# Relational graph layer on one core: H of the last six weights by seven quarter products instead of eight, a relation later

### Which function is being tuned?

```python
def _L0_gnn_ref(input, heads, tails, rel, W_self, b_self, W_rel, b_rel):
    h_self = input @ W_self.T + b_self
    H_all = jnp.einsum('rod,nd->rno', W_rel, input) + b_rel[:, None, :]
    msg_to_heads = H_all[rel, tails]
    msg_to_tails = H_all[rel + R, heads]
    agg = jax.ops.segment_sum(msg_to_heads, heads, num_segments=N) \
        + jax.ops.segment_sum(msg_to_tails, tails, num_segments=N)
    return jax.nn.relu(h_self + agg)
x = _layernorm(x + _L0_gnn_ref(x, src, dst, edge_type_8, ...), axis=-1)
```

### Which lines change?

H of the first ten weights is made as before, in the first stage. For the last six the blocks 0 to 3 of x (512 rows) and the weight are seen as two by two quarters of 256 x 256, and the product of these 512 x 512 matrices is made of seven products of quarters (Winograd's form) instead of eight; block 4 (the "short" one) is made as before. Each quarter product is twelve matmuls of 256 columns, two row halves of six. The sums of quarters of x (s1 to s4) are made once, by GpSimd, from a second load of x into `acc`, the sums of quarters of W (t1 to t4) for each weight, by GpSimd in place in `wf`; ScalarE writes their high parts, VectorE (for x) and GpSimd (for W) their low parts. The products go one after another to bank 5, and VectorE adds them to the bias and to partial sums. The eight steps of one weight lie in one relation, at the places of `P2`. The six weights are made in relations 1 to 6 instead of 0 to 5, so their slots of H move (`LATE`, `SPARE`). Splitting the eleventh weight goes from the first stage to relation 0.

```diff
-W_SEEDED = 2 * G2
+W_SEEDED = SLOTS - 1
 W_POOL = SINGLES - W_SEEDED
...
-A_SLOTS = [1, 5, 9, 13, 17]
-P2 = [("a", A_SLOTS.index(s)) if s in A_SLOTS else ("h", (s - 10) // 2) if s >= 10 and s % 2 == 0 else None
-      for s in range(20)]
+PAIR = 2 * P
+X_SUMS = ["s1", "s3", "s2", "s4"]
+W_SUMS = ["t1", "t3", "t2", "t4"]
+W_NEED = ["t2", "t3", "t4", "t1"]
+STEPS = [("short", None), ("x11", "w11"), ("x12", "w21"), ("s2", "t2"), ("s3", "t3"), ("x22", "t4"), ("s1", "t1"),
+         ("s4", "w22")]
+FIRST_STEPS = [0, 1, 3, 6]
+WS = len(STEPS)
+MADE = SINGLES - SLOTS
+TAKEN = [0, 2, 5, 6, 7]
+SPARE = 1
+LATE = [0, 2, 3, 4, 5, 6]
+P2 = [("a", 0), ("h", 0), None, ("h", 1), ("a", 1), None, ("h", 2), None, ("h", 3), ("a", 2), ("h", 4), None,
+      ("a", 3), ("h", 5), None, ("h", 6), ("a", 4), None, ("h", 7), None]
...
@@ GpSimd
+            def w_sums(rnd, k, odd):
+                pool.wait_ge(w_lp, rnd * (W_POOL * KD) + (k * (2 * KD) + (odd * KD + KD + 1)))
+                gate(pool)
+                for i, (name, a, b) in enumerate((("t1", "w12", "w11"), ("t3", "w22", "w12"), ("t2", "w22", "t1"),
+                                                  ("t4", "w21", "t2"))):
+                    if i > 0:
+                        pool.wait_ge(t_sum, made_at(rnd, k, odd, 4, i))
+                        gate(pool)
+                    nc.gpsimd.tensor_tensor(w_q(odd, name), w_q(odd, a), w_q(odd, b), ALU.subtract).then_inc(t_sum, 1)
...
+            def relation(rnd, k, odd):
+                w_sums(rnd, k, odd)
+                late_low(rnd, k, odd, 0)
+                for i in range(4):
+                    low_t(rnd, k, odd, i)
+                late_low(rnd, k, odd, 1)
+                for i in range(2, 2 + KD):
+                    low_w(rnd, k * 2 + (odd + 1), 1 - odd, i - 2)
+                    if i < NB:
+                        late_low(rnd, k, odd, i)
...
@@ ScalarE
+                def relation(i, par, k, odd):
...
+                    unit(0)
+                    late_bias(rnd, k, odd)
+                    late_high(rnd, k, odd, 0)
+                    for j in range(4):
+                        t_high(rnd, k, odd, j)
+                    unit(1)
+                    late_high(rnd, k, odd, 1)
+                    next_w((0, 1))
+                    unit(2)
+                    next_w((2, 3))
+                    unit(3)
+                    late_high(rnd, k, odd, 2)
+                    late_high(rnd, k, odd, 3)
+                    unit(4)
+                    late_high(rnd, k, odd, 4)
...
@@ VectorE
+            def take_step(rnd, k, odd, j):
+                dve.wait_ge(g_mm, made_at(rnd, k, odd, WS, j + 1))
...
+                if j == 0:
+                    last = with_bias(dest, bias[:, odd, :], b_h2[:, :])
+                elif j == 1:
+                    with_bias(m_left, left)
+                    last = with_bias(m_right, right)
+                elif j == 2:
+                    last = with_bias(dest, left)
+                elif j == 3:
+                    last = with_sum(u2, m_right)
+                elif j == 4:
+                    last = with_sum(u3, m_right)
+                else:
+                    last = with_sum(dest, {5: m_left, 6: u3, 7: u2}[j])
+                last.then_inc(g_step, 1)
...
@@ TensorE
+                def h_step(k, odd, j):
+                    if j == 0:
+                        pe.wait_ge(w_lp, rnd * (W_POOL * KD) + (k * (2 * KD) + (odd * KD + KD + 1)))
+                    pe.wait_ge(g_step, made_at(rnd, k, odd, WS, j + 1))
+                    x_name, w_name = STEPS[j]
+                    if w_name in W_NEED:
+                        pe.wait_ge(t_lo, made_at(rnd, k, odd, 4, W_NEED.index(w_name) + 1))
...
+                    for m in range(2 if w_name else 1):
+                        for kk in range(2 if w_name else KD):
+                            for xh, wh in ((0, 0), (0, 1), (1, 0)):
+                                if w_name is None:
+                                    dest, x_part = b_h2[:, :], XT[:, kk, xh, (NB - 1) * P:NP]
+                                    w_part = whl[:, odd, wh, kk * D:(kk + 1) * D]
+                                else:
+                                    dest = b_h2[:, m * PAIR:(m + 1) * PAIR]
...
+                    last.then_inc(g_mm, 1)
...
-                with pe.Fori(0, 3) as k:
-                    relation(k * 2, k, k * 4, 0, True)
-                    relation(k * 2 + 1, k, (k * 4 + 2) % SLOTS, 1, True)
-                relation(R - 2, 3, 2, 0, False)
-                last_relation(4, 1)
+                relation(0, (0, 1), 0, first=True)
+                pe.wait_ge(h_t, rnd * SEEDED + SEEDED + NB)
+                gate(pe)
+                with pe.Fori(0, 2) as k:
+                    relation(k * 2 + 1, (k * 4 + 2, k * 4 + 3), 1, (k, 0))
+                    relation(k * 2 + 2, (k * 4 + 4, k * 4 + 5), 0, (k, 1))
+                relation(R - 3, LATE[0:2], 1, (2, 0))
+                relation(R - 2, LATE[2:4], 0, (2, 1), last_h=True)
+                last_relation(LATE[4:6], 1)
```

More of the change, by code:

```diff
@@ L173, in build, with w_q, t_part @@
         edges = sb("edges", [P, 2, COLS], f32)
-        ends_i = sb("ends_i", [ROWS, 3, ET], i32)
+        early = sb("early", [P, 3 * D], f32)
+        ends_i = early[0:ROWS, 0:3 * ET].bitcast(i32).rearrange("p (i n) -> p i n", i=3)
         si, di, ei = (ends_i[:, i, :] for i in range(3))
[L177 to L181, removed]
+        hb_i, ts_f, tmp_f, head0, tail0 = (early[0:ROWS, (3 + i) * ET:(4 + i) * ET] for i in range(5))
+        hb_i, head0 = hb_i.bitcast(i32), head0.bitcast(i32)
+        x_q = {"x11": acc[:, 0:2, 0:PAIR], "x12": acc[:, 2:4, 0:PAIR],
+               "x21": acc[:, 0:2, PAIR:D], "x22": acc[:, 2:4, PAIR:D]}
+        s_f = {"s1": x_q["x22"], "s3": x_q["x21"], "s2": x_q["x11"], "s4": x_q["x12"]}
+        s_hl = {"s1": acc[:, NB - 1, :].rearrange("p (k d) -> p k d", k=2)}
+        for name, left in zip(X_SUMS[1:], X_SUMS):
+            s_hl[name] = s_f[left]
+        s_hl = {name: place.bitcast(f16).rearrange("p k (h d) -> p k h d", h=2) for name, place in s_hl.items()}
+        m_left, m_right, u2 = (early[:, i * D:(i + 1) * D].rearrange("p (m d) -> p m d", m=2) for i in range(3))
+        u3 = s_f[X_SUMS[-1]]
+        def w_q(slot, name):
+            a, c = {"w11": (0, 0), "w12": (0, 1), "w21": (1, 0), "w22": (1, 1),
+                    "t1": (0, 0), "t3": (0, 1), "t2": (1, 1), "t4": (1, 0)}[name]
+            return wf[:, slot, a * 2 * D:(a + 1) * 2 * D].rearrange("p (k d) -> p k d", k=2)\
+                [:, :, c * PAIR:(c + 1) * PAIR]
+        t_hl = Hb[:, SPARE, :, :, :].rearrange("p m h d -> p (m h d)")[:, 0:4 * 2 * D]\
+            .rearrange("p (t h k d) -> p t h k d", t=4, h=2, k=2)
+        def t_part(name, part):
+            return t_hl[:, W_NEED.index(name), part, :, :]
+        t_pair = [t[:, i, :].rearrange("p (m d) -> p m d", m=2) for i in range(2)]
         code_i = sb("code_i", [ROWS, ET_R], i32)
@@ L243, in build @@
         h_hi = sem("h_hi")
-        h_lo = sem("h_lo")
+        x_again = sem("x_again")
+        s_sum = sem("s_sum")
+        s_hi = sem("s_hi")
+        s_lo = sem("s_lo")
+        t_sum = sem("t_sum")
+        t_hi = sem("t_hi")
+        t_lo = sem("t_lo")
+        g_mm = sem("g_mm")
+        g_step = sem("g_step")
+        late_hi = sem("late_hi")
+        late_lo = sem("late_lo")
         hot_done = sem("hot_done")
@@ L287, in build, with made_at, late_t, late_part @@
         block = ctx.enter_context(nc.Block())
+        def made_at(rnd, k, odd, per_single, plus):
+            return rnd * (MADE * per_single) + (k * (2 * per_single) + (odd * per_single + plus))
+        def late_t(odd, i):
+            place = (odd * NB + i) % 2
+            return t[:, place, :] if i == 0 else t_pair[place]
+        def late_part(k, odd, i, part):
+            slot = Hb[:, bass.ds(slot_of(k, odd), 1), :, part, :].rearrange("p a m d -> p (a m) d")
+            if i == 0:
+                return slot[:, NB - 1, :]
+            m, c = {1: (0, 0), 2: (1, 0), 3: (1, 1), 4: (0, 1)}[i]
+            return slot[:, 2 * m:2 * m + 2, c * PAIR:(c + 1) * PAIR]
         def gate(e):
@@ L336, in _, with relation @@
                 sp.dma_start(table_rows, zeros[:, :].bitcast(f32)).then_inc(table_clear, 16)
-                for s in range(2, W_SEEDED + 2):
+                for s in range(2, SLOTS + 2):
                     load_w_early(s)
-                for hb in range(NB - 1):
+                for hb in range(NB):
                     transpose(rnd * UPR + hb, hb, 0)
-                load_w_early(W_SEEDED + 2)
-                transpose(rnd * UPR + NB - 1, NB - 1, 0)
-                def relation(k, par, load):
+                sp.wait_ge(acc_in, rnd * NB + NB)
+                gate(sp)
+                sp.dma_start(acc[:, 0:KD, :], xt[:, :, 0:(NB - 1) * P]).then_inc(x_again, 16)
+                def relation(i, par, load=None):
                     for hb in range(NB):
```

(158 more changed lines are left out.)

129 lines of the change are left out of this document (69 added, 60 removed).

### What did one profiled run look like?

One profiled execution on the slowest core, in us unless ns is written; L12 is line 12 of the kernel. 1 busy time (PEld: TensorE's weight loads), 2 busy tenths in 40 slices (PEclk: granted clock), 3 DMA queues, 4 the chain that ended last, 5 costly groups with the idle time before them and its releaser, 6 DMA issues.

```text
span 442.0 us, 8122 instructions
## 1 busy us (share of the span) xinstructions
PE 433.3 (98%) x2294; PEld 218.3 (49%) x2294; DVE 266.6 (60%) x682; ACT 196.4 (44%) x421; POOL 153.7 (35%) x153
## 2 busy tenths in 40 slices
PE   8999999999999999999999999999999999999995
PEld 5445545555555454445544544544554454545444
DVE  4988889888989997245453335454444434443054
ACT  5477677776776563332233143133223213411333
POOL 5146676666762000342143035115205313420000
PEclk9999999999999999999999999999999999999999
DMA  7825232233123325113103201410420110192111
GB/s 276 298 56 115 95 122 37 108 98 120 46 101 103 118 46 141 30 41 122 35 16 108 56 15 39 125 30 23 125 41 18 39 30 15 39 129 48 31 45 72
DMA packets 37500, 34.80 MB, mean 79 GB/s; under 512 B 30319, under 2 KB 30700, under 8 KB 35422
## 3 DMA queue, kind: packets, MB, share of 16 engines
q1 hardware_dynamic: 32414, 29.62, 24.9%
q10 hardware_dynamic: 2592, 4.72, 3.7%
q0 software_dynamic: 2464, 0.11, 0.5%
HBM read 26.49 MB, written 1.38 MB: 63 GB/s over the span
## 4 chain that ended last, share of the span: by engine, by line
PE 88%; DVE 7%; issue 1%; DMA 1%; ACT 1%; SPq 1%; DVEq 0%; ACTq 0%
PE bank L981 42%; PE bank L1101 34%; PE bank L1128 5%; PE bank L1022 4%; PE bank L1045 2%; DVE oh L832 1%; DMA Hb<-in_xt_dram 1%; DVE oh L827 1%; DVE Hb L890 1%; PE bank L1053 1%; DVE whl L718 1%; SPq L308 0%; SPq L305 0%; DVE XT L705 0%; SPq L304 0%
## 5 line engine op out<-in xcount | busy, mean ns | idle before, releaser
L981 PE MATMUL bank<-whl,XT 128*128 128x512 f16 x960 | 224.4, 379 | 0.3 <-ACT bank L583 0.3
L1101 PE MATMUL bank<-Hb 128*128 (+1 forms) x700 | 161.8, 379 | 0.0
L981 PEld LDWEIGHTS bank<-whl,XT 128*128 128x128 f16 x960 | 91.6, 97 | 98.2 <-ACT bank L583 0.5
L1101 PEld LDWEIGHTS bank<-Hb 128*128 128x128 f16 x700 | 68.1, 98 | 74.2
L448 POOL DMA_INDIRECT table<-code_i,table_at x76 | 75.8, 997 | 44.1 <-issue 44.1
L827 DVE TENSOR_TENSOR oh<-iota,edges 128x768 f16<-128x768 f16 x40 | 38.2, 956 | 66.8 <-PE bank L1022 66.8
L414 POOL TENSOR_TENSOR Hb<-t,Hb 128x512 f32 x30 | 42.6, 1421 | 79.3 <-ACT Hb L560 79.3
L832 DVE TENSOR_SCALAR oh<-iota,edges 128x210 f16<-128x210 f16 x240 | 67.0, 348 | 0.0
L424 POOL TENSOR_TENSOR whl<-wf,whl 128x512 f16<-128x512 f32 x24 | 28.1, 1170 | 101.8 <-ACT whl L538 101.8
L560 ACT ACTIVATE Hb<-t 128x512 f32 x30 | 18.9, 630 | 93.7 <-DVE t L786 93.7
L786 DVE SCALAR_TENSOR_TENSOR t<-bias,bank 128x512 f32<-128x512 f32 x30 | 20.6, 686 | 61.0 <-PE bank L981 61.0
(11 more groups left out here) (93 smaller groups left out, 233.0 us busy)
## 6 DMA issues: line engine op xcount, KB each, us to landing
wf<-in_w_dram SPq DMA_DIRECT2D x16, 1024.0 KB
bias<-in_b_dram ACTq DMA_DIRECT2D x17, 256.0 KB, 3.2
table<-code_i,table_at POOLq DMA_INDIRECT x76
wf<-in_w_dram SPq DMA_DIRECT2D x2, 512.0 KB, 7.1
Hb<-in_x_dram SPq DMA_DIRECT2D x1, 1024.0 KB
out_dram<-Hb SPq DMA_DIRECT2D x4, 256.0 KB
Hb<-in_xt_dram SPq DMA_DIRECT2D x3, 320.0 KB, 5.3
wf<-in_w_self_dram SPq DMA_DIRECT2D x3, 256.0 KB, 5.6
```

What stands on the lines that cost most here:

```text
L981: last = nc.tensor.matmul(dest[:, :], XT[:, k, xh, m * P:(m + 1) * P], whl[:, wslot, wh, k * D:(k + 1) * D], start=(k, xh, wh) == mm[0] an ...
L1101: last = nc.tensor.matmul(bank[nb][:, :], lhs[:, kb, nb * P:(nb + 1) * P], Hb[:, ds(slot + d, 1), kb, hl, :].rearrange("p a d -> p (a d)") ...
```

### How fast was the old version?

| | |
|---|---|
| median time | 443.65 us |
| the profiled execution: its own time, its span | 444.05 us, 442.0 us |
| TensorE matmuls busy | 433.3 us, 98% of the span, x2294 |
| VectorE busy | 266.6 us, 60% |
| ScalarE busy | 196.4 us, 44% |
| GpSimd busy | 153.7 us, 35% |
| L981, products of H, 512 columns | x960, 224.4 us |
| L1101 and L1128, A times H | x700 and x120 |
| granted clock | 1.00 in every stretch up to 425 us, 0.99 behind |

### Faster or slower?

The edit cost 0.83% of the run time.

The kernel after the change takes 447.4 us, the median of four runs (447.21 to 447.61), against 443.71 us before: ratio 1.0083, 95% interval 1.0066 to 1.0101. It is slower by 3.7 us. The span of the profiled execution went from 442.0 to 445.5 us.

What follows compares the result with a forecast made beforehand. TensorE was taken to bound the kernel, hardly ever idle after 20 us. 443.65 - 7.5 (products) + 4.3 (boundaries) + 0.3 (last relation) was stated as 441.2 us, range 437.8 to 443.9.

Steps and rivals of the forecast that it cites:

- What the seven products save: Late weights on TensorE: 11.7 us each instead of 12.95, 0.108 us per 256-column matmul; 7.5 us freed over six weights.
- What the boundary costs: Between relations: a 4.1 us chain through GpSimd against 3.4 us of TensorE work; about 0.85 us idle at five boundaries, 4.3 us.
- Relations 0 and 1: Steps inside a relation, 2 us or more apart, leave room for 0.7 us evacuations; relation 0 has time for x's sums.
- The end: Last relation: TensorE waits for the same chain without its last step, behind 3.02 us of work; about 0.3 us.
- The rival named: GpSimd's subtractions beside VectorE's one-hots stretch to about 1.8 us, boundary 2.1 us or more, about 447 us; slower given 0.13.

### Why was the prediction wrong?

The forecast was 441.2 us with a range of 437.8 to 443.9; the kernel took 447.4 us against 443.7 before. The main cause of the loss is that TensorE waits for GpSimd at each of five boundaries between relations, 1.3 to 1.84 us each, 8.5 us in all and 9.3 us with the modelled tails of 0.16 us. That is more than the 7.2 us that the seven products save. Of the 9.3 us, 4.4 come from the order of GpSimd's instructions alone and 4.9 from VectorE and GpSimd holding each other up there. Moving the one GpSimd subtraction ahead brought 443.3 us; moving it and also leaving out most of VectorE's one-hots brought 436.0 us, and moving it with GpSimd's sums of W and their low parts cut to four columns 436.1 us.

The forecast's own terms, 443.65 - 7.5 + 4.3 + 0.3, add up to 440.8 us and not to the 441.2 us that it states; the slip is small beside the miss.

**What the seven products save: right.** The prediction said 7.5 us, from 0.108 us for a 256-column matmul. A product of twelve took 1.31 us, so a weight costs 2.59 + 7 x 1.31 = 11.76 us instead of 12.95, 1.2 us less, 7.2 us for six. With all waits in the relations removed but the one that the kernel before had, the kernel took 436.0 us, 7.7 us below before; the small rest lies in the first stage, after which the long products began 0.6 us earlier in that run (165.58 us instead of 166.15; in the kernel after the change 165.22).

**What the boundary costs: the step that failed.** The mechanism was named: the first group of a weight waits for the last quarter of the weight's low part, which GpSimd subtracts only behind the last low part of H. Its size was put at 0.85 us a boundary, 4.3 us in all; it was 9.3 us. The sum had been formed from instructions read where VectorE and GpSimd happened not to overlap. In the new place they do:

- the last subtraction took 1.87 us instead of 1.15, because VectorE's next 768-column one-hot compare had begun 0.5 us before it, and
- the evacuation at the head of the chain began 0.5 us after its product instead of 0.13, because the one-hots before it had been stretched (the compare to 1.88 us from 0.96, six short ones to 2.08 us from 1.19) by GpSimd's subtractions.

That is 1.1 us on top of 0.85, and 2.0 us were lost at such a boundary (a wait of 1.84 us and the tail). The run with six of seven one-hot instructions left out and GpSimd's order unchanged is the test: the same subtraction took 1.15 us, the five waits were 0.5 to 0.8 us and made 4.4 us with tails, and the kernel took 440.8 us. That is the predicted boundary, and it shows that this term missed just the overlap.

The page "SBUF — State Buffer" of the Trainium skill, section "Who interferes with whom", says that a VectorE instruction with two SBUF inputs, or in a two-port mode, and a GpSimd instruction that reads SBUF exclude each other for the whole instruction, whichever came first. The trace nearly agrees: at one boundary of the kernel after, a GpSimd subtraction that began at 263.80 us, beside a 768-column compare of VectorE that ended at 264.65, took 0.72 us longer than alone, and the compare, which had begun 0.09 us behind another subtraction, took 0.92 us longer. With full exclusion they would have lost 0.85 and 1.07 us, so each lost some 0.14 us less than that.

**Relations 0 and 1: a second miss, put at nothing.** The prediction held that relation 0 has time for the sums of x and that steps are far enough apart. Two waits for VectorE appeared there, 0.6 us for one-hots and 0.7 us for the first evacuation, the first behind a one-hot set stretched by GpSimd's sums (six short ones took 4.34 us), the second behind the work that had piled up on VectorE from it. Cutting the sums of W and their low parts to four columns took both away, and the time from 447.4 to 445.6 us.

**The end: put at 0.3 us, did not come.** The last relation's wait for the last low part did not come up: that part was ready at 420.79 us, just before TensorE reached it (418.67 us and ten matmuls of 0.216 us).

**The rival named was the one that came.** The prediction gave about 447 us for the case that the subtractions stretch to 1.8 us beside the one-hots. That is what the last one before each wait did (1.87 us), and slower had been given a chance of only 0.13. That its total fell so near 447.4 us is in part luck: it had 2.1 us at each of five boundaries, where 9.3 us were measured in all, and the waits of relations 0 and 1, which it did not have, made up for the difference. The trace of the kernel before already had the sign. GpSimd's subtraction for a low part of H took about 1.15 us in most places and 1.76 to 1.87 us in twelve of thirty, where a one-hot compare ran beside it, and six short one-hots took 3.02 us instead of 1.19. The subtraction for the next weight's low part, the last link of the chain, had never met a compare there and took 1.15 to 1.23 us. Timeline of the kernel before:

```profile
264.66 0.96 DVE L827 TENSOR_TENSOR oh<-iota,edges 128x768 f16<-128x768 f16 x1 [0.77 <-PE bank L1022]
264.85 1.77 POOL L414 TENSOR_TENSOR Hb<-t,Hb 128x512 f32 x1 [2.41 <-ACT Hb L560]
...
265.53 3.02 DVE L832 TENSOR_SCALAR oh<-iota,edges 128x210 f16<-128x210 f16 x6
```

The spans of the two profiled executions differ by +3.5 us. The terms: -7.2 (products), -0.9 (earlier start of the relations), -1.1 (the wait of relation 0 before), +3.0 (four waits of relations 0 and 1 after, with tails), +9.3 (boundaries), sum +3.1; 0.4 us is not assigned.

**Moving the subtraction alone was not enough.** I had expected 438.1 us from it and 443.3 came. GpSimd, free sooner, ran the sums of W against VectorE's one-hot set, which lasted 5.5 us instead of 2.4, and six waits of 0.3 to 0.8 us (5.3 us in all with tails, one of them there before the move) stood at the evacuation behind it. With the sums and their low parts cut as well there were none. Starting the sums 3.8 us later instead made it much worse, 465.3 us: the last sum and five low parts then fell, in a row, on the next one-hot set.

### What carries over to other kernels?

When a change gives GpSimd more work, price its instructions and VectorE's by the rows in which the two overlap, not by the lone ones: here 1.87 against 1.15 us, 1.9 against 0.96 us, and on average 0.7 against 0.2 us for a short one in a set of six. On a TensorE-bound kernel look for the last instruction in an in-order queue that the next stage needs, and for what stands ahead of it only by the order of the program; then ask what the freed engine will run into, since moving one instruction brought 4.1 us of the 9.3 us that it seemed to hold.

### What did the runs show of the hardware that was not expected?

- Short VectorE instructions beside a row of GpSimd subtractions lose most. Six 210-column compares take 1.19 us alone, 4.34 us beside the sums and 5.80 us beside the subtractions for low parts: each time one of them runs beside a GpSimd instruction of some 1.15 to 1.3 us it takes 1.17 to 1.34 us itself, and 0.26 us where none does. In the row of 5.80 us five of the six were caught in this way, so many short instructions suffer more than one long one (0.96 to 2.0 us).
- In the run in which GpSimd began the sums of W 3.8 us later TensorE idled for 3.1 us at a time, and in the 4.6 us after it had begun again the granted clock was 0.64, a mix of the two levels 2.4 and 1.2 GHz; four 512-column matmuls took 1.91 us instead of 1.02. It was 0.50 to 0.64 behind each of the six waits of that run. Waits of 1.84 us in the kernel after left the clock at 1.00. The 18.5 us of waits of that run alone don't make its 465.3 us: 436.1 + 18.5 + 1 = 455.6 us, against 466.4 us of the profiled execution. The low clock makes up the rest: TensorE was busy for 438.2 us with the same 2510 matmuls that took 426.4 us in the run with the subtraction moved and the sums cut (436.1 us), 11.8 us more. No run took the low clock away by itself.
